# Re-ordered keys, context read-ahead and 164 early maxima in a Perceiver cross-attention

**Trace summary.** One profiled execution on the slowest core, in us unless ns is written; L12 is line 12 of the kernel. 1 busy time (PEld: TensorE's weight loads), 2 busy tenths in 40 slices (PEclk: granted clock), 3 DMA queues, 4 the chain that ended last, 5 costly groups with the idle time before them and its releaser, 6 DMA issues. The chain is left out here.

```text
span 677.2 us, 13577 instructions
## 1 busy us (share of the span) xinstructions
PE 625.8 (92%) x5406; PEld 341.0 (50%) x5406; DVE 460.3 (68%) x831; ACT 410.0 (61%) x575; POOL 79.8 (12%) x90
## 2 busy tenths in 40 slices
PE   6997999997999999999999999887798997799998
PEld 5743566332333333333333333323456665699997
DVE  5713898987999999999999999401453687601102
ACT  3244422355898898889889889996036673123331
POOL 9234300244000000000000000000250000100002
PEclk9989999998999999999999999998798899699999
DMA  8339750147411111111100000000594000764502
GB/s 321 80 66 278 229 161 0 32 107 196 137 37 36 49 47 33 40 49 48 48 25 24 2 1 2 1 2 1 174 355 157 1 2 0 265 226 144 182 33 71
DMA packets 42890, 62.02 MB, mean 92 GB/s; under 512 B 6208, under 2 KB 30656, under 8 KB 42736
## 3 DMA queue, kind: packets, MB, share of 16 engines
q1 hardware_dynamic: 41936, 60.01, 28.9%
q0 software_dynamic: 896, 1.18, 0.6%
HBM read 48.07 MB, written 13.11 MB: 90 GB/s over the span
## 5 line engine op out<-in xcount | busy, mean ns | idle before, releaser
L491 DVE TENSOR_REDUCE wq<-bank 128x1 f32<-128x512 f32 x447 | 280.9, 683 | 15.6 <-PE bank L670 7.8
L468 ACT ACTIVATE area<-score_b,undo 128x1024 f32<-128x1024 f32 x128 | 143.6, 1122 | 33.5 <-PE score_b L784 30.5
L468 ACT ACTIVATE area<-score_a,undo 128x1024 f32<-128x1024 f32 x128 | 143.0, 1117 | 1.5 <-PE score_a L784 1.5
L792 PE MATMUL bank<-area,values 128*17 128x256 f32 x2048 | 136.6, 384 | 0.2 <-ACT area L468 0.2
L670 PE MATMUL bank<-kst,qst 50*128 50x512 f16 x319 | 90.2, 385 | 3.5 <-DVE wq L491 1.7
L792 PEld LDWEIGHTS bank<-area,values 128*17 128x17 f32 x2048 | 47.7, 97 | 53.5 <-issue 26.8
L1628 ACT ACTIVATE hT<-h_bank,b 128x128 f32<-128x128 f32 x88 | 23.9, 383 | 51.1 <-PE h_bank L1703 51.1
L670 PEld LDWEIGHTS bank<-kst,qst 50*128 50x128 f16 x319 | 21.8, 93 | 64.5 <-DVE wq L491 53.3
L784 PE MATMUL score_a<-qst,kst 50*128 50x256 f16 x384 | 47.5, 274 | 5.5 <-ACT area L468 5.4
L306 POOL TENSOR_TENSOR parts<-kf,parts 128x512 f16<-128x512 f32 x32 | 37.0, 1155 | 106.8 <-ACT parts L441 104.1
L491 DVE TENSOR_REDUCE wq<-score_b 128x1 f32<-128x512 f32 x65 | 42.4, 683 | 4.8 <-PE score_b L670 2.6
(11 more groups left out here) (234 smaller groups left out, 761.0 us busy)
## 6 DMA issues: line engine op xcount, KB each, us to landing
w<-in_L_ffn_W SPq DMA_DIRECT2D x19, 1024.0 KB, 6.4
area<-in_ctx SPq DMA_DIRECT2D x16, 512.0 KB, 7.2
k_parts<-parts SPq DMA_DIRECT2D x32, 256.0 KB, 3.5
kst<-k_parts SPq DMA_DIRECT2D x48, 128.0 KB, 2.6
kst<-k_parts SPq DMA_DIRECT2D x48, 64.0 KB, 2.6
area<-k_parts SPq DMA_DIRECT2D x16, 128.0 KB
slots<-zeros SPq DMA_DIRECT2D x1, 1408.0 KB, 7.1
y_slots<-ys SPq DMA_DIRECT2D x9, 128.0 KB, 1.7
```

What stands on the lines that cost most here:

```text
L468: act.activation(probs[r].rearrange("p h n -> p (h n)"), scores[u % 2], ACT.Exp, scale=undo[:, batch:batch + 1]).then_inc(s_ex, 1)
L491: v.reduce_max(maxes[:, k, c:c + 1], job_bank(job), AXX).then_inc(s_jd, 1)
L792: mm = pe.matmul(acc[32 * j:32 * j + D + 1, :], values[:, i // GROUPS * UNITS + u, i % GROUPS * HG + j, :], probs[u % len(probs)][:, j, :] ...
```

**Timings so far.**

| | before |
|---|---|
| median of 3 runs | 678.38 us (673.72 to 680.24) |
| profiled execution: time, span | 678.93 us, 677.2 us |
| busy share of the span: PE, DVE, ACT, POOL | 92%, 68%, 61%, 12% |
| DVE maxima of scores, L491 | 512 of 683 ns |
| ACT exponentials, L468 | 256 of about 1120 ns |

**Computes.**

```python
qh = (q @ Wq.T + bq).reshape(B, Nq, H, D).transpose(0, 2, 1, 3)    # q = layernorm(x)
kh = (k @ Wk.T + bk).reshape(B, Nkv, H, D).transpose(0, 2, 1, 3)   # k = v = context
vh = (v @ Wv.T + bv).reshape(B, Nkv, H, D).transpose(0, 2, 1, 3)
attn = jax.nn.softmax(jnp.einsum('bhqd,bhkd->bhqk', qh, kh) * scale, axis=-1)
out = jnp.einsum('bhqk,bhkd->bhqd', attn, vh)
```

**Patch.** The projection order becomes v0 to v2, k0 to k7, v3 to v7, and then k and v of each chunk of batch 1 in turn. The maxima of batch 0's chunks and the key scale move ahead of the query's work on VectorE. Batch 1's chunks are read from HBM twice: once into the space of key stack 1, for their maxima alone, and again into four slots of the context area for the projections. Stack 0 is loaded chunk by chunk. Jobs begin in step 8 instead of 12, and 164 instead of 128 lie between the steps.

```diff
-        STEPS = [("v", n) for n in range(6)] + [("k", n) for n in range(8)] + [("v", n) for n in range(6, 16)] \
-            + [("k", n) for n in range(8, 16)]
-        SCALE_STEP = 21
-        HEAD_STEP = 12
-        HEAD_WEIGHT = {n: 5 if n in MAX_STEP.values() else 7 for n in range(HEAD_STEP, len(STEPS))}
+        STEPS = [("v", n) for n in range(3)] + [("k", n) for n in range(8)] + [("v", n) for n in range(3, 8)] \
+            + [(kind, n) for n in range(8, 16) for kind in "kv"]
+        LAST_BOUND_STEP = 8
+        HEAD_STEP = 8
+        HEAD_WEIGHT = {n: 6 if n < 10 else 7 for n in range(HEAD_STEP, len(STEPS))}
+        RING = 4
+        def slot_of(n):
+            return n if n < CHUNKS else n % RING
...
-        HEAD_MAX = 128
+        HEAD_MAX = 164
...
+            def read_ahead(n):
+                if n - CHUNKS >= QUARTERS:
+                    sp.wait_ge(s_cm, n - QUARTERS + 1)
+                sp.dma_start(ahead[n % QUARTERS], t["ctx"][n, :, :, :]).then_inc(s_ah[n % QUARTERS], 16)
...
+            def first_keys(chunk):
+                stored(chunk)
+                load_keys(0, chunk // 2, slice(chunk % 2 * CHUNK, (chunk % 2 + 1) * CHUNK), s_first[chunk])
...
+            read_ahead(CHUNKS + QUARTERS)
+            store_keys(0)
+            store_queries()
+            for m in range(1, CHUNKS):
+                store_keys(m)
+                if m <= 3:
+                    read_ahead(CHUNKS + QUARTERS + m)
+                if m == 1:
                     load_queries()
+                first_keys(m - 1)
+                if m >= 5:
+                    next_ctx(m + 3)
+            first_keys(CHUNKS - 1)
+            sp.wait_ge(s_cm, NCHUNK)
+            for q in range(QUARTERS):
+                load_keys(1, q)
+            next_ctx(11)
+            for m in range(CHUNKS, NCHUNK):
+                store_keys(m)
+                if m < CHUNKS + QUARTERS:
+                    load_keys(2, m - CHUNKS)
+                    next_ctx(m + RING)
...
@@ VectorE: ahead of the query's product
+            for n in range(3, CHUNKS):
+                context_max(n)
+            key_bound(0)
+            dve.wait_ge(s_one, 3)
+            make_scale(0, 0)
...
+            for n in range(CHUNKS + 1, NCHUNK):
                 context_max(n)
-            key_bound(0)
-            key_scale(1, 0)
+            key_bound(1)
+            make_scale(2, 1)
...
+            for step in range(HEAD_STEP, len(STEPS)):
+                for half in range(2):
+                    job = max_jobs(job, head_jobs_at(step, half))
...
@@ TensorE: projections behind the query's product
+            bound_job(0, 0, 1)
+            pe.wait_ge(s_kw, 2 * 16)
             project(3, 0)
-            bound_job(0, B, 1)
-            project(4, 0)
-            project(5, 0)
-            bound_job(1, 0, 2)
+            bound_job(1, B, 2)
             job = 2
-            for step in range(6, len(STEPS)):
+            for step in range(4, len(STEPS)):
```

More of the change, by code:

```diff
@@ L126, in cross_attention @@
         QUART = NKV // QUARTERS
-        kst = [[k[:, q, :, :] for q in range(QUARTERS)]
-               for k in (sb(f"kst{i}", [P, QUARTERS, 2, QUART], F16) for i in range(KBUFS - 1))]
+        stacks = [sb(f"kst{i}", [P, QUARTERS, 2, QUART], F16) for i in range(KBUFS - 1)]
+        kst = [[k[:, q, :, :] for q in range(QUARTERS)] for k in stacks]
+        ahead = [k.rearrange("p j n -> p (j n)").bitcast(F32).rearrange("p (k n) -> p k n", k=KT) for k in kst[1]]
         kst.append([area[:, 4 + q, :].bitcast(F16).rearrange("p (j n) -> p j n", j=2) for q in range(QUARTERS)])
@@ L170, in cross_attention @@
         s_ctx = [sem(f"ctx_in_{i}") for i in range(CHUNKS)]
+        s_ah = [sem(f"ctx_ahead_in_{i}") for i in range(QUARTERS)]
         s_id = sem("ident_ready")
@@ L190, in cross_attention @@
         s_sg = sem("key_scale_ready")
+        s_ud = sem("score_scale_ready")
         s_pj = sem("half_product_written")
@@ L196, in cross_attention @@
         s_ks = [sem(f"key_parts_stored_{i}") for i in range(2)]
+        s_first = [sem(f"first_keys_in_{i}") for i in range(CHUNKS)]
         s_kq = [[sem(f"key_stack_in_{i}_{q}") for q in range(QUARTERS)] for i in range(KBUFS)]
@@ L207, in cross_attention @@
         s_y = sem("out_product")
-        STEPS = [("v", n) for n in range(6)] + [("k", n) for n in range(8)] + [("v", n) for n in range(6, 16)] \
-            + [("k", n) for n in range(8, 16)]
-        MAX_STEP = {8 + m: 10 + m if m < 6 else 12 + m for m in range(CHUNKS)}
-        SCALE_STEP = 21
-        HEAD_STEP = 12
-        HEAD_WEIGHT = {n: 5 if n in MAX_STEP.values() else 7 for n in range(HEAD_STEP, len(STEPS))}
+        STEPS = [("v", n) for n in range(3)] + [("k", n) for n in range(8)] + [("v", n) for n in range(3, 8)] \
[6 more added lines that the diff above has]
+            return n if n < CHUNKS else n % RING
         GJOBS = HG * 2 * MAXC
-        HEAD_MAX = 128
+        HEAD_MAX = 164
         MAX_JOBS = NG * GJOBS
@@ L222, in cross_attention @@
         JOB_PAIRS = PAIRS * (NG - 1) - 3
-        HEAD_JOBS = HEAD_MAX + 2 + B + 1
         FULL = 2 * D + 2 + D
@@ L245, in shift_due @@
             return m // GJOBS - 1 if m >= GJOBS and m % GJOBS == SHIFT_LAG - 1 else None
+        HEAD_JOBS = HEAD_MAX + 2 * sum(shift_due(m) is not None for m in range(HEAD_MAX)) + B + 1
         def job_bank(job):
@@ L267, in keys_in @@
         def keys_in(i):
-            return 16 * (KEY_LOADS * (i // KBUFS + 1) + (2 if i % KBUFS == KBUFS - 1 else 0))
+            return 16 * (KEY_LOADS * (i // KBUFS + (1 if i % KBUFS else 0)) + (2 if i % KBUFS else 0))
         block = ctx.enter_context(nc.Block())
@@ L294, in _ @@
                 eng.wait_ge(s_qz, r + 1)
[L295 to L299, removed]
+            for q in range(QUARTERS):
+                for r in range(2):
+                    eng.dma_start(kst[0][q][HROWS * r + SROW:HROWS * r + SROW + 2, :, :].rearrange("p j n -> p (j n)"),
+                                  t["ones"][:, 0:2 * QUART]).then_inc(s_kones, 16)
             for m in range(NCHUNK):
@@ L314, in load_ctx @@
             def load_ctx(n):
-                sp.dma_start(ctxT[n % CHUNKS], t["ctx"][n, :, :, :]).then_inc(s_ctx[n % CHUNKS], 16)
+                sp.dma_start(ctxT[slot_of(n)], t["ctx"][n, :, :, :]).then_inc(s_ctx[slot_of(n)], 16)
+            def read_ahead(n):
+                if n - CHUNKS >= QUARTERS:
+                    sp.wait_ge(s_cm, n - QUARTERS + 1)
+                sp.dma_start(ahead[n % QUARTERS], t["ctx"][n, :, :, :]).then_inc(s_ah[n % QUARTERS], 16)
             load_ctx(0)
@@ L320, in _ @@
             load_ctx(1)
+            weights(wk, t["wk"], s_kw)
+            sp.dma_start(bk[:], t["bk"]).then_inc(s_kw, 16)
             load_ctx(2)
@@ L323, in _ @@
             sp.dma_start(bq[:], t["bq"]).then_inc(s_qw, 16)
[L324 to L327, removed]
+            for n in range(3, CHUNKS):
                 load_ctx(n)
+            for n in range(CHUNKS, CHUNKS + QUARTERS):
+                read_ahead(n)
             sp.dma_start(bo[:], t["bo"].partition_broadcast(P)).then_inc(s_w, 16)
@@ L348, in load_queries, with load_keys @@
                                      q_parts[blocks, :, :, :].rearrange("a (d r j) g n -> r (a d) j (g n)", r=2, j=2)[r, :, :, :]).then_inc(s_qin, 16)
-            def load_keys(i, q):
-                own = slice(q * QUART, (q + 1) * QUART)
-                dst, done = kst[i % KBUFS][q], s_kq[i % KBUFS][q]
+            def load_keys(i, q, part=slice(0, QUART), done=None):
+                own = slice(q * QUART + part.start, q * QUART + part.stop)
+                dst, done = kst[i % KBUFS][q], done or s_kq[i % KBUFS][q]
                 for r in range(2):
@@ L355, in load_keys, with stored @@
                     for row, rows in ((0, 2 * D), (2 * D + 2, D)):
-                        sp.dma_start(dst[HROWS * r + row:HROWS * r + row + rows, :, :],
+                        sp.dma_start(dst[HROWS * r + row:HROWS * r + row + rows, :, part],
                                      k_parts[i, 0:rows, heads, own]).then_inc(done, 16)
-                    if i == KBUFS - 1:
+                    if 0 < i < KBUFS:
                         sp.dma_start(dst[HROWS * r + SROW:HROWS * r + SROW + 2, :, :].rearrange("p j n -> p (j n)"),
                                      t["ones"][:, 0:2 * QUART]).then_inc(done, 16)
-            def stored(quarter):
+            def stored(chunk):
                 for s in range(2):
-                    sp.wait_ge(s_ks[s], 2 * 16 * (quarter + 1))
+                    wait_past(sp, s_ks[s], 2 * 16 * ((chunk + 2 - s) // 2))
+            def first_keys(chunk):
+                stored(chunk)
+                load_keys(0, chunk // 2, slice(chunk % 2 * CHUNK, (chunk % 2 + 1) * CHUNK), s_first[chunk])
             def of_step(kind, n):
@@ L371, in next_ctx, with store_keys @@
             def next_ctx(n):
```

(88 more changed lines are left out.)

**Outcome.** Slower: a run takes 1.5% more time than it did.

The change made the kernel about 1.5% slower: 686.67 us (median of 4 runs, 686.13 to 688.51) against 676.34 us for the kernel before (the three runs above and a fourth, 673.72 to 680.24); the ratio is 1.0153, 95% interval 1.0092 to 1.0214. The profiled execution is the longest of the four, with a time of 688.51 us and a span of 686.8 us.

What follows compares the result with a forecast made beforehand. The prediction took VectorE's maxima to bound the body and TensorE to set the head's pace. From 678.4 us, minus 20 in the body, plus 7 in the head, it forecast 665 us, 655 to 677 in 8 of 10 cases.

Steps and rivals of the forecast that it cites:

- 20 us less in the body: Body: 36 of 384 maxima leave it, 22 us of VectorE work, for a gain of 19 to 20 us over 109 pairs.
- 7 us more in the head: Head: it ends at 170 us, 7 us later than before, as three value steps moved out of a stretch with room.
- the first maxima come at about 50 us: Head: first score maxima after five key steps instead of six, at about 50 us instead of 64 us.
- the second context read falls into idle DMA time: Transfers: the second read of the context falls into time when DMA is idle; no size of its own was given.
- the 10 us won on the key scale: Head, VectorE: the key scale comes ahead of the query's work, about 10 us earlier than the 36.4 us before.
- 4.6 us for a key step: Head, key steps: (64 - 36.4) / 6 = 4.6 us each, used to place the first maxima.
- 24 steps at 5.0 us: Head, after the first maxima: 24 steps with slightly more maxima each, at about 5.0 us, ending the head at 170 us.
- that exponential at about 163 us: Kernel before: the first exponential starts at about 163 us, after 20 steps of 4.95 us from 64 us.
- The named way to slower: Head, SyncE's single order: TensorE loses 1.5 us in each of 24 steps; 36 us later, 701 us; slower had 0.11.
- 2.18: Body: a pair of units takes about 2.18 us instead of 2.37 us, still above ScalarE's own work for a pair.

**Why the prediction was wrong.**

The prediction was 665 us (655 to 677): 20 us less in the body, 7 us more in the head. Measured by the start of the first and last value matmul: 14.9 us less and 23.7 us more.

**The main cause: one wait of 16.7 us in the head.** The change put a matmul that joins batch 1's bound ahead of step 8, in front of the rest of batch 0's keys and all score jobs. (The bound is the number from which a batch's key scale is made; it needs the maxima of all eight chunks of the batch.) TensorE took its matmuls in the order of its program: from 43.6 to 60.3 us it did nothing. With the bound joined four steps later the first key matmuls of step 8 ran at 43 us, so they needed nothing else. The last three of batch 1's chunks had been issued for reading only between 40.6 and 52.8 us, each behind a key store, into DMA engines that were busy 0.99 of the time, and were reduced at 47, 55 and 58 us. With these three reads left out (maxima of other chunks in their place) the kernel took 673.34 instead of 686.67 us, 13.3 us less. Issuing the same reads at 35 to 37 us gave back 10.1 us, and joining the bound four steps later 6.8 us.

**The step that failed** is "the first maxima come at about 50 us", with its companion "the second context read falls into idle DMA time". The forecast took the pace of the key steps for the only limit on that moment and never asked where in each engine's order the new read, its maxima and its bound stood. The idle DMA time lay from 36 to 45 us in the kernel before, where next to nothing moved; the change issues its first key store at 33.4 instead of 44.7 us, and in the same stretch its DMA engines were 0.95 busy. The first score maximum ran at 65.0 us, against 64.07 us before: the 10 us won on the key scale were lost whole. With the three late reads left out it ran at 48.4 us, and the head ended 8.4 us later than in the kernel before, where 7 us were forecast. That 48.4 lies so near to 50 is partly luck: 4.0 us of it are a wait for key loads that the forecast doesn't name, and its 4.6 us for a key step were an average over waits (in the kernel before, undisturbed key steps start 3.4 us apart).

The pace behind the first maximum was nearly right. 24 steps at 5.0 us were forecast; the body began 191.0 - 65.0 = 126 us after the first maximum, against 167.3 - 64.1 = 103 us for the 20 steps of before: about 5.2 us for a step in both, if the time from the last step to the first value matmul is counted in. Counted to the first exponential, as the forecast did, it is 5.1 us in the changed kernel and 5.0 before. (The forecast has that exponential at about 163 us in the kernel before; it starts at 164.6 us.)

**The named way to slower** was near and still missed. It did see SyncE's single order, with transfers standing behind key stores; but it put the loss on the reload of batch 1's context, spread over 24 steps, and it came in one piece from the read for the maxima.

**The wait was not alone.** With the bound joined four steps later TensorE stood 7.2 us at the first key loads instead, and lost about 3 us more where the bound was then joined, with the granted clock at 0.50 for part of it. With the late reads left out the wait for the key loads was still 4.0 us. What makes these 4.0 us, the chain from key store to key load or SyncE's order of issue, was not tried.

**The clock added a little to it.** From 60 to 65 us, after the wait, TensorE was granted 0.50 of its clock, that is 1.2 of 2.4 GHz; four key matmuls took 3.76 us at 60.7 us against 1.98 us at 72.8 us. The Trainium skill, page "TensorE: Matmul & The Clock Gate", section "Part 1: The HAM clock gate", calls the throttled state the default, which activity releases; the trace agrees with its 0.50 behind 16.7 us of idle time. Without the late reads the slow stretch was shorter but there too. Of the 15.3 us by which the body then began earlier, the shorter waits are 16.7 - 4.0 = 12.7 us; 1.6 us were won before the wait, since that execution had its key scale at 24.9 instead of 26.4 us; the key matmuls behind the wait account for the last 1 us (3.03 and 2.11 us for the first two groups of four, against 3.76 and 2.51 us).

**The early maxima did what was forecast of them, in a smaller size.** Put back to 128 in the changed kernel, they moved the start of the body 7.2 us earlier and made the body 14.9 us longer, and the kernel took 691.24 us. In the head, where TensorE sets the pace, one of them costs 7.2 / 36 = 0.20 us; in the body it saved 14.9 / 36 = 0.41 us, not the 0.55 us (20 us over 36) that was forecast. That term was too large because it let VectorE stay the only limit: with less work VectorE's maxima waited 10.5 instead of 4.6 us, mostly for TensorE, between 200 and 400 us, and a pair went from 2.40 to 2.25 us, not to 2.18.

Taken apart by these runs, the end of the body moved by +7.2 us for the early maxima in the head, -14.9 us in the body, and +16.5 us for the new order, together +8.8 us; the run with 128 early maxima, which shows the +16.5 us, has 16.6 us of wait at the bound. So the loss was that one wait. But without it the idea is worth less than forecast: with the late reads left out the kernel took 0.9932 of the time of the kernel before (interval 0.9907 to 0.9956), some 5 us less instead of 13.

**What to carry to other kernels.**

When work is moved earlier, list for each engine what now stands in front of what in its order, and give every wait in that list its own arrival time; a pace of the stage says nothing on a wait for data that only a later stage needs. Don't join a value where it could first be ready if it is used only later (here eight steps later; joining it right there was not tried), and issue its reads ahead of the stream they would have to share the queues with. Expect a second wait behind the first: moving the bound alone gave back 6.8 us, leaving out its late reads 13.3 us. The Trainium skill, page "DMA: Bandwidth & Descriptors", section "Rules for kernel authors", says it for one transfer: issue early, compute, wait late. The two runs that did one half of it each gave back 10.1 us (the three reads issued earlier) and 6.8 us (the bound waited for four steps later).

**What the runs showed of the hardware.**

- A 512 KB read into the key stack's space took from 3.5 to 14.8 us to land in the changed kernel (median 10.0). The three late ones were in use 6.3 to 7.5 us after SyncE issued them, while the DMA engines were 0.99 busy.
- An exponential of 128x1024 has a duration of 1.11 to 1.12 us, but two in a row start 1.00 us apart; a maximum of 128x512 has 0.68 us and starts 0.61 us apart. Sums of durations overstate both engines by about a tenth.
